# A convolution, Mamba and mixture-of-experts image kernel: sums one step behind on GpSimd, gates moved off VectorE, and broadcasts of B at the head of a step's late jobs

### Which function is being tuned?

```python
# x: (32, 56, 56, 64)
x = x + conv3x3(ln(x))
t = x as tokens; t = t + moe_top2_of_8(ln(t))          # hidden 128, "f"
x = x + mamba(ln(x))
t = x as tokens; t = t + (ln(t) + moe_top2_of_8(ln(t)))  # hidden 64, "b"

# mamba, for each sequence of 56 and each s of 16 states
dA = exp(dt * A[:, s]);  dBu = dt * xc * B[s]
h_t = dA_t * h_(t-1) + dBu_t
y = sum over s of h * C[s]
y = (y + xc * D_skip) * silu(z)                          # skip and gate
out = rmsnorm(y @ W_out.T) * ln_w
```

### Which lines change?

POOL adds the product of two steps ago instead of one. The skip term is written first, by ScalarE, into `ysum`, and POOL adds all 16 products to it; the gate goes to POOL. A mask load stands two half-steps later after its buffer's last use; the additions `y_t` of the back experts stand 4 steps after their copy instead of 2. PE's `spread` is the first of a step's late jobs, not the last.

```diff
@@ ticks()
         put(p + 12, st, "pre_dt", k)
+        put(p + 12, st, "skip", k)
...
-            half = max(2 * tick - 2 + ahead, free[-MSLOTS] if len(free) >= MSLOTS else 0)
+            half = max(2 * tick - 2 + ahead, free[-MSLOTS] + 2 if len(free) >= MSLOTS else 0)
...
-                tick_ = half // 2 + (4 if tag == "f" and pair[1] < NG - 1 else 2)
+                tick_ = half // 2 + (2 if (tag, pair[1]) == ("f", NG - 1) else 4)
...
         early[t].append(("M", "core", *step))
-        late[t].append(("M", "spread", *step))
+        late[t].insert(0, ("M", "spread", *step))
@@ POOL
             def accumulate(a, t):
                 k, s = divmod(t, S)
-                if s == 0:
-                    return
                 n = cols(k)[-1]
                 pool.wait_ge(*nth("g_done", a, t + 1))
-                if s == 1:
-                    pool.wait_ge(*nth("out_copied", a, k - 1))
-                    before = state[:, (t - 1) % NST, :n]
+                if s == 0:
+                    pool.wait_ge(*nth("skip_done", a, k + 1))
                 else:
-                    pool.wait_ge(*nth("acc_done", a, k * (S - 1) + s - 1))
-                    before = ysum[:, k % 2, :n]
-                TT(ysum[:, k % 2, :n], before, state[:, t % NST, :n], ALU.add).then_inc(sems["acc_done"], 1)
+                    pool.wait_ge(*nth("acc_done", a, t))
+                TT(ysum[:, k % 2, :n], ysum[:, k % 2, :n], state[:, t % NST, :n], ALU.add).then_inc(sems["acc_done"], 1)
+            def post_gate(body, a, k):
+                n, b = cols(k)[-1], k % 2
+                pool.wait_ge(*nth("acc_done", a, S * (k + 1)))
+                pool.wait_ge(*nth("z_done", a, k + 1))
+                TT(ysum[:, b, :n], ysum[:, b, :n], zg[:, b, :n], ALU.mult).then_inc(sems["y_done"], 1)
             def core(body, a, k, s):
-                if S * k + s:
-                    accumulate(a, S * k + s - 1)
+                if S * k + s >= 2:
+                    accumulate(a, S * k + s - 2)
             def core_tail(body, a):
+                accumulate(a, TICKS_N - 2)
                 accumulate(a, TICKS_N - 1)
@@ ACT
+            def skip(body, a, k):
+                use(LOGS)
+                n, b = cols(k)[-1], k % 2
+                act.wait_ge(*nth("out_copied", a, k - 1))
+                act.wait_ge(*nth("xc_done", a, k + 1))
+                go(ysum[:, b, :n], xc[:, b, :n], ACT.Copy, scale=dskip[:, :]).then_inc(sems["skip_done"], 1)
@@ DVE, product
-                if old >= 0:
-                    dve.wait_ge(*nth("acc_done", a, old // S * (S - 1) + max(old % S, 1)))
-                else:
-                    dve.wait_ge(*nth("acc_done", a, old % S - (S - 1)))
+                dve.wait_ge(*nth("acc_done", a, old + 1))
@@ DVE
-            def post_gate(body, a, k):
-                n, b = cols(k)[-1], k % 2
-                dve.wait_ge(*nth("acc_done", a, (k + 1) * (S - 1)))
-                dve.scalar_tensor_tensor(out=ysum[:, b, :n], in0=xc[:, b, :n], scalar=dskip[:, :], in1=ysum[:, b, :n],
-                                         op0=ALU.mult, op1=ALU.add).then_inc(sems["y_skip"], 1)
-                dve.wait_ge(*nth("y_skip", a, k + 1))
-                dve.tensor_tensor(ysum[:, b, :n], ysum[:, b, :n], zg[:, b, :n], ALU.mult).then_inc(sems["y_done"], 1)
```

More of the change, by code:

```diff
@@ L394, in build @@
                   "dt_abs", "dt_relu", "dt_exp", "dt_done",
-                  "dtx_done", "y_skip", "y_done", "out_copied", "r_squared", "r_summed"):
+                  "dtx_done", "skip_done", "y_done", "out_copied", "r_squared", "r_summed"):
             sem(n, NCH)
@@ L400, in build @@
             sem(n, NCH * 4)
-        sem("acc_done", NCH * (S - 1))
+        sem("acc_done", TICKS_N)
         for n in ("misc_ready0", "misc_ready1", "h_ready", "gelu_done", "weighed", *(f"bias_loaded{n}" for n in range(2)),
@@ L696, in expert_weigh @@
                 TT(hid[:, slot, :n], hid[:, slot, :n], mask[:, m, wh, :n], ALU.mult).then_inc(sems["weighed"], 1)
+            def post_gate(body, a, k):
[3 more added lines that the diff above has]
+                TT(ysum[:, b, :n], ysum[:, b, :n], zg[:, b, :n], ALU.mult).then_inc(sems["y_done"], 1)
             def core(body, a, k, s):
-                if S * k + s:
-                    accumulate(a, S * k + s - 1)
+                if S * k + s >= 2:
+                    accumulate(a, S * k + s - 2)
             def core_tail(body, a):
+                accumulate(a, TICKS_N - 2)
                 accumulate(a, TICKS_N - 1)
             parts = dict(ln2=ln2, ln5=ln5, rms2=rms2, ln_add=ln_add, mamba_add=mamba_add, pre_log=pre_log, pre_dt=pre_dt,
-                         expert_weigh=expert_weigh, core=core, core_tail=core_tail)
+                         expert_weigh=expert_weigh, post_gate=post_gate, core=core, core_tail=core_tail)
             iterations(pool, lambda body: run_jobs(body, parts))
@@ L905, in _ @@
                          route=route, weights_t=weights_t, expert_in=expert_in, y_copy=y_copy, pre_in=pre_in, pre_silu=pre_silu, pre_proj=pre_proj,
-                         pre_log=pre_log, pre_mid=pre_mid, decay=decay, post_out=post_out)
+                         pre_log=pre_log, pre_mid=pre_mid, decay=decay, skip=skip, post_out=post_out)
             def part(body):
@@ L1150, in core_tail @@
                 product(a, TICKS_N - 1)
-            def post_gate(body, a, k):
-                n, b = cols(k)[-1], k % 2
-                dve.wait_ge(*nth("acc_done", a, (k + 1) * (S - 1)))
-                dve.scalar_tensor_tensor(out=ysum[:, b, :n], in0=xc[:, b, :n], scalar=dskip[:, :], in1=ysum[:, b, :n],
-                                         op0=ALU.mult, op1=ALU.add).then_inc(sems["y_skip"], 1)
-                dve.wait_ge(*nth("y_skip", a, k + 1))
-                dve.tensor_tensor(ysum[:, b, :n], ysum[:, b, :n], zg[:, b, :n], ALU.mult).then_inc(sems["y_done"], 1)
             parts = dict(ln1=ln1, ln4=ln4, rms1=rms1, post_sum=post_sum, cstack=cstack, mstack=mstack, conv_t=conv_t, route=route,
                          y_t=y_t, pre_gate=pre_gate, pre_split=pre_split,
-                         pre_parts=pre_parts, core=core, core_tail=core_tail, post_gate=post_gate)
+                         pre_parts=pre_parts, core=core, core_tail=core_tail)
             iterations(dve, lambda body: run_jobs(body, parts))
```

### What does the profiler show before the change?

The page is one execution under the profiler, slowest core; times in us unless marked ns, Lnnn a source line. Parts: engine busy times, 40 slices in busy tenths (PEclk is TensorE's granted clock), DMA queues, the critical chain, the costliest instruction groups (busy, mean ns, idle before and its releaser), DMA issues. The chain is left out here.

```text
span 14060.2 us, 164603 instructions
## 1 busy us (share of the span) xinstructions
PE 8316.3 (59%) x29383; PEld 3253.3 (23%) x29383; DVE 10775.9 (77%) x16877; ACT 8130.9 (58%) x15252; POOL 9737.1 (69%) x8859
## 2 busy tenths in 40 slices
PE   4566656665555655556555566555665555655555
PEld 2222222222222222222222222222222222222222
DVE  3877777777787777777778777777777787777876
ACT  3565556655556655566555665556655556655564
POOL 4676667676677766677666776667676677766675
PEclk7677667776777767777767767767777677776675
DMA  3454445544445444454444554444544445444453
GB/s 75 109 124 111 107 103 121 121 112 108 109 110 128 113 110 106 110 125 115 111 109 104 127 123 110 108 107 116 124 113 111 107 108 127 114 111 106 109 127 96
DMA packets 993603, 1575.67 MB, mean 112 GB/s; under 512 B 320400, under 2 KB 723008, under 8 KB 992320
## 3 DMA queue, kind: packets, MB, share of 16 engines
q1 hardware_dynamic: 992320, 1562.62, 45.5%
HBM read 1498.01 MB, written 64.23 MB: 111 GB/s over the span
## 5 line engine op out<-in xcount | busy, mean ns | idle before, releaser
L688 POOL TENSOR_TENSOR ysum<-ysum,state 128x448 f32<-128x448 f32 (+1 forms) x3584 | 3648.4, 1018 | 2880.5 <-DVE state L1131 2861.7
L1146 DVE TENSOR_TENSOR_SCAN pB<-dA,pB 128x448 f32<-128x448 f32 (+1 forms) x4096 | 3959.4, 967 | 3.8
L696 POOL TENSOR_TENSOR hid<-hid,mask 128x448 f32<-128x448 f32 (+1 forms) x3072 | 3161.2, 1039 | 86.5 <-ACT hid L815 47.8
L1141 DVE TENSOR_TENSOR pB<-dtx,pB 128x448 f32<-128x448 f32 (+1 forms) x4096 | 2276.3, 556 | 1091.7 <-PE pB L1344 953.0
L1344 PE MATMUL pB<-bc,pickm 128*128 128x448 bf16 (+1 forms) x4096 | 1668.9, 420 | 2271.0 <-DVE state L1131 2230.8
L889 ACT ACTIVATE dA<-dt,A 128x440 f32<-128x440 f32 (+1 forms) x4096 | 2151.9, 603 | 1079.2 <-POOL dt L669 1053.1
L1131 DVE TENSOR_TENSOR state<-pB,rows_b 128x448 f32<-128x448 f32 (+1 forms) x4096 | 2287.0, 558 | 150.7 <-DMA rows_b<-rows_d 133.5
L1297 PE MATMUL pY<-hid,wout_f 128*64 128x448 f32 (+1 forms) x4096 | 1162.3, 655 | 909.0 <-POOL hid L696 905.5
L815 ACT ACTIVATE hid<-pH,hbias_f 128x336 f32<-128x336 f32 (+1 forms) x2048 | 1086.5, 581 | 1025.3 <-PE pH L1280 1019.1
L1344 PEld LDWEIGHTS pB<-bc,pickm 128*128 128x128 bf16 x4096 | 424.7, 107 | 4564.9 <-DVE state L1131 3239.5
L1280 PE MATMUL pH<-dual_f,win_f 64*128 64x448 f32 (+1 forms) x4096 | 1179.0, 659 | 419.3 <-ACT hid L815 411.8
(11 more groups left out here) (177 smaller groups left out, 14353.0 us busy)
## 6 DMA issues: line engine op xcount, KB each, us to landing
rows_b<-rows_d SPq DMA_DIRECT2D x1024, 448.0 KB, 5.0
rows_b<-rows_d SPq DMA_DIRECT2D x1024, 336.0 KB, 4.7
mask<-weights_f_d SPq DMA_DIRECT2D x1024, 224.0 KB, 4.7
mask<-weights_f_d SPq DMA_DIRECT2D x1024, 168.0 KB, 4.4
mask<-weights_b_d SPq DMA_DIRECT2D x512, 224.0 KB, 4.4
mask<-weights_b_d SPq DMA_DIRECT2D x512, 168.0 KB, 3.5
xin<-in_x_dram SPq DMA_DIRECT2D x128, 196.0 KB
residual_d<-x SPq DMA_DIRECT2D x32, 784.0 KB, 4.9
```

What stands on the lines that cost most here:

```text
L688: TT(ysum[:, k % 2, :n], before, state[:, t % NST, :n], ALU.add).then_inc(sems["acc_done"], 1)
L696: TT(hid[:, slot, :n], hid[:, slot, :n], mask[:, m, wh, :n], ALU.mult).then_inc(sems["weighed"], 1)
L1141: dve.tensor_tensor(h, dtx[:, k % 2, :n], h, ALU.mult).then_inc(sems["dBu_done"], 1)
L1146: dve.tensor_tensor_scan(out=h, data0=dA[:, s, :n], data1=h, initial=0.0, op0=ALU.mult, op1=ALU.add).then_inc(sems["scan_done"], 1)
```

### How fast was the old version?

| | |
|---|---|
| median of 3 runs | 14047.23 us |
| profiled execution, its own time | 14061.96 us |
| its span in the trace | 14060.2 us |
| granted TensorE clock, mean | 0.71 |
| DVE busy | 10775.9 us (77%) |
| POOL busy | 9737.1 us (69%) |
| PE matmul busy | 8316.3 us (59%) |
| ACT busy | 8130.9 us (58%) |
| DMA, mean rate | 112 GB/s |

### What happened to the run time?

New time over old: 1.0056, so slower.

The changed kernel took 14149.15 us, the median of 7 runs (14135.36 to 14150.84), against 14066.65 us for the kernel before in its own 7 runs. The ratio is 1.0056, interval 1.0043 to 1.0069: 0.56% slower. The profiled execution spans 14147.0 us, granted clock 0.71 as before. From here on the sums are said to be one step behind DVE's product in the kernel before and two steps behind it in the changed kernel; where a recorded text or the title says "one step behind", one step more than before is meant.

The account below looks back on a forecast made before the run. In-order queues waiting for one another in each step, DVE's the longest, were taken to set the time. Savings of 500 + 450 + 150 = 1100 us, less about 400 returned, left 700 us: 13350 us, range 12900 to 13800.

Parts of the forecast that it names:

- The step that failed: DVE's 953.0 us wait for PE's broadcast of B: moved ahead of the late jobs, half was to be saved, 450 us.
- in return expert matmuls start later by about 0.4 us a step, off DVE's path: PE's queue: the price named for the earlier broadcast, about 0.4 us a step on expert matmuls, off DVE's path.
- Gates off DVE, 500 us of 644.5: DVE's queue, mostly in the scan: skip and gate leaving it save 500 us, the rest being new waits for POOL.
- the 2861.7 us of the forecast: POOL's wait at its additions for DVE's product, in which most of its added 520 us was to fit.
- POOL's lag: POOL's additions: one step further behind, POOL finds DVE's product finished, so most of its added 520 us fits.
- Later y additions, 150 us: Back half's y additions, two steps later: a fifth of their 828.1 us wait for transposes saved, 150 us.
- later masks, nothing: Mask loads placed later: no gain counted.
- 400 given back: Coupled waits (decays, rows, POOL's long layernorm operations against four state buffers) were to return about 400 us of the 1100.
- The way to the other side: POOL's 520 us in nearly full expert stretches, sums holding back DVE, late masks: 900 us new waits, 14300 us; slower 0.07.

### Why was the prediction wrong?

The changed kernel is 0.56% slower (14149.15 us), where 13350 us, 5% faster, was forecast.

- **The main cause is the place of the broadcast.** PE broadcasts B two steps ahead of its use, and can start only when DVE's product of the present step has freed the PSUM bank. As the last of PE's late jobs the broadcast holds back nothing of the step; as the first it holds back all of them. With it put last again and everything else as changed the kernel took 13800.13 us (ratio 0.9823), 349 us less; put first alone in the kernel before it took 14534.33 us (1.0349). PE's idle time before the broadcast was 2230.8 us before and 3463.3 us after. The Trainium skill, page "TensorE: Matmul & The Clock Gate", section "Step-by-step: what each phase is for", says: "The MATMULs themselves stay in program order". The trace agrees: the matmul on `xc`, ready at 6747.2 us, starts at 6753.81, right behind the broadcast.
- **One chain carries the larger part of it.** The matmuls of `pre_proj`, which turn `xc` into B, C and dt, feed ScalarE, in whose queue the layernorm statistics stand behind them; with these POOL gives PE the normalised image, and PE's transposes end the wait of DVE. With the broadcast behind `pre_proj` alone, in 8 of an image's 128 steps, the kernel took 13886.81 us (0.9867), 262 of the 349 us. The rest is held by other jobs: steps 11 to 31 of an image took 85.1 us in the changed kernel, 84.5 with `pre_proj` in front and 79.5 with the broadcast last. Which jobs they are was not taken apart; the experts' matmuls are not among them, as the kernel with the broadcast ahead of these only took 13830.45 us (0.9829), the same within the intervals as with it last.
- **The step that failed** is "DVE stands 953.0 us for the broadcast of B ... I take half, 450 us", with its "in return expert matmuls start later by about 0.4 us a step, off DVE's path". The wait did fall by half, to 478.2 us. But it was priced as time of the kernel, and the price of the move was sized by the broadcast's own length, not by the wait that it carries with it (7.38 us of PE's idle time at step 7 of the image looked at), and only for experts. The term of +450 us was one of -349 us. Two runs show that this wait was no time to win: in the kernel with the broadcast last, the fastest of all measured, DVE waits 1215.8 us for B; with the broadcast ahead of the experts' jobs only it waits 782.7 us, and the time is the same within the intervals.
- **Gates off DVE, 500 us of 644.5.** The direction was right, the size is not confirmed. DVE's busy time fell by 540 us, and POOL took the work within its idle time, as forecast (its waits for the product fell from 3363.3 to 1762.4 us; the 2861.7 us of the forecast left out the first sum of each chunk, with 501.6). With the gates back on DVE the changed kernel took 14588.98 us, 440 us more. With the broadcast first and the sums one step behind, as in the kernel before, skip and gate off DVE with the later masks and y additions took it from 14534.33 to 14085.62 us, 449 us. But with the broadcast last, the whole of the change but the new order is worth 249 us (14048.98 to 13800.13), and DVE's wait for B is 1215.8 us there, where it was 953.0: some of what left DVE's queue came back as waiting. For these parts the forecast had 500 us of the gates and 150 of the y additions, less 400 given back, so 250. That this meets the 249 is at least in part luck: the 400 us were meant for the whole change, and the parts were not measured one by one.
- **POOL's lag was no help.** It was said that POOL, with its sums two steps behind, finds the product finished, and that its additional work then fits. It still waits 1762.4 us for the product, and the work fits without the lag: with sums one step behind again POOL waits 2652.0 us for DVE, and the kernel took 14085.62 us (1.0022 against 1.0056). The lag brings 141.6 us in which DVE's product waits for a state buffer, 1.7 without.
- **Later y additions, 150 us; later masks, nothing.** In steps 32 to 127 of an image the changed kernel with the broadcast last gains 5.3 us over the kernel before, gates and y additions together. The y additions were not tried apart, so how much of it is theirs stays open. Their waits fell from 828.1 to 743.1 us in that kernel, less than forecast, and rose to 1011.2 in the changed one. The masks were not tried apart either; with sums one step behind POOL's wait for the masks of the back experts is 27.0 us, as in the kernel before (26.2), and 102.8 in the changed kernel.
- **The way to the other side** that was named, POOL's added work in the expert stretches, is not what happened: steps 32 to 127 became faster (302.9 to 297.0 us an image), steps 0 to 31, without experts, slower (130.2 to 139.3 us).

### What carries over to other kernels?

In an in-order queue a job brings its wait along: here one matmul a step, moved from last to first, cost 349 us of some 14000. Before a job is moved ahead, ask what it waits for, which jobs with their inputs ready would stand behind it, and whom those feed; a large idle total between an instruction and its consumer is no saving if the ring closes by another way, as it did here. A write into a rotating buffer whose slot comes free late is best placed behind the jobs that feed other engines; in this kernel it was enough to put it behind those outside the experts.

### What was not expected of the hardware?

The skip and gate on DVE were dear where POOL was at work. In the kernel before, the gate of one chunk stood at this place of the timeline:

```profile
6708.30 3.46 POOL L626 TENSOR_TENSOR xh_f<-xin,stat_c 112x1792 f32<-112x1792 f32 x1
6708.74 3.38 DVE L1159 TENSOR_TENSOR ysum<-ysum,zg 128x336 f32<-128x336 f32 x1
```

The shortest such gate took 0.507 us and this one 3.38, ending 0.4 us after POOL's operation that began before it. With skip and gate on DVE, the sums two steps behind and the broadcast first, the skip operation took 2202 ns in the mean instead of 1369, the gate 747 instead of 1148, together 755.1 us instead of 644.5. The scan (968 ns) and DVE's multiplies by B and C (some 557 and 560 ns), which read PSUM, each had the same mean within 1% in every kernel. The Trainium skill, page "SBUF — State Buffer", section "SBUF: two separate sides", tells of a shared port pair that goes, for a whole instruction, to whichever starts first of a DVE instruction with two SBUF inputs and a GpSimd instruction that reads SBUF, while the other is blocked. These rows agree with it, as far as POOL's rough spans can tell; no run here took POOL's work away to test it. By that, part of the 644.5 us that skip and gate took on DVE was waiting. On POOL the 256 gates took 260.4 us. Of the 644.5 us DVE was spared 540: another operation of DVE with two inputs from SBUF, which makes a part of B and C, took 370.3 us in the changed kernel instead of 289.1, and these are its rows before and after:

```profile
L1117 DVE TENSOR_TENSOR bc<-rest,bc 32x448 bf16<-32x448 f32 (+1 forms) x256 | 289.1, 1129 | 152.1 <-ACT bc L881 146.0
...
L1130 DVE TENSOR_TENSOR bc<-rest,bc 32x448 bf16<-32x448 f32 (+1 forms) x256 | 370.3, 1447 | 136.0 <-ACT bc L886 130.0
```
